# The last batch's padding-only chunks are left out of the row gathers of a graph kernel

## The chip, the cores and the metric

The kernel runs on one core of one Trainium2 chip. The time is the device time of one execution in microseconds, and less is better. The kernel before took 4333.85 us, the median of three runs (4334.01, 4333.85 and 4329.24 us).

## The reference, cut to what matters

Two graph layers are applied to 12,500 nodes with 128 features. There are 212,500 edges, sorted by destination node.

```python
h = relu(layernorm(x))                              # stage A
msg = relu(h[src] + edge_attr)                      # edge stage 0: h's rows by src
x = x + relu(((1 + eps) * h + segment_sum(msg, dst)) @ W1 + b1) @ W2 + b2   # stage B
h = relu(layernorm(x))
bf = ssp(ssp(exp(-gamma * (dist - mu)**2) @ W1 + b1) @ W2 + b2)  # made in edge stage 0
msg = h[src] * edge_attr * bf * cut(dist)           # edge stage 1: h's rows by src
x = x + ssp(segment_prod(msg, dst) @ W3 + b3)       # stage C
```

## The kernel before

**Tiling.** Nodes lie in 25 groups of 512. Edges lie in batches of B = 512, each made of T = 4 chunks of 128 edges, one edge to a partition. The number of batches is rounded up to a multiple of 104, which here gives NB = 416 (212,500 / 512 = 415.04). 415 batches hold 212,480 edges, so the last batch, number 415, holds 20 real edges, all in its first chunk. The rest of that chunk and its other three chunks are padding: source row 0, attribute 0, distance 0, and as destination the node behind the last one.

**The five stages.** Stage A normalises the rows and writes them to HBM (h0). Edge stage 0 runs over the 416 batches. Stage B runs over the 25 groups: two layers, a layer norm, and h1 written to HBM. Edge stage 1 runs again over the 416 batches. Stage C runs over the 25 groups and writes the output.

**The gathers.** GpSimd (POOL) issues for every batch four indirect DMAs, one for each chunk (`gather`, line 315). Each fetches 128 rows of 512 bytes of h0 or h1 at the indices in `src_i`. In edge stage 0 they land in a ring of 26 slots (`held`), in edge stage 1 in four buffers (`ga`). Each adds 16 to one of four semaphores when it has landed, so a full batch is worth 64; the function `fills` gives the count to wait for.

**Who waits for them in edge stage 0.** After the gathers of batch b, GpSimd's queue waits for those of b-1 and counts `rows_in` up (line 331); after the last batch it waits for that one too (line 333). VectorE waits for `rows_in`, adds the rows to the edge's attributes (line 782, `message`), builds a one-hot tile (line 216), multiplies the filter (line 787), and one step later adds the batch's window to the accumulator (line 768). ScalarE applies the ReLU (line 431). TensorE makes the window (line 527). When the last batch is filtered, SyncE writes its filter (line 262) and only then issues five loads of x by columns (line 279), whose first is waited for by stage B's first group (line 809). Stage B begins on TensorE (lines 560 and 565) when the last window is in the accumulator. GpSimd's first gather of edge stage 1 waits for all 25 writes of h1 (line 285), which SyncE issues.

**Who waits for them in edge stage 1.** In step s, ScalarE first copies the scan of batch s-3 (line 464), then waits for the gathers of batch s and scales each chunk's rows twice (lines 471 and 473). TensorE in step s turns batch s-1 (line 493, eight transposes), then the scan of batch s-2 (four transposes, the same line), then makes the window of batch s-3 (lines 593, 596, 599). VectorE multiplies the turned rows by the filtered edges (lines 867 and 868), scans them (line 872), and two steps on multiplies the window into the accumulator (line 855). Stage C starts on TensorE (line 610) after the last window. All queues are in program order, and the order is written out by hand.

Of the kernel before, what the change touches and what calls it, by code (L numbers as in the profile page):

```python
# [14 lines left out]
P = 128  # L15
T = 4
B = P * T
# [13 lines left out]
def fills(b, slot, ring, per):  # L31

    return per // ring * (b - slot) + per


def wait(engine, semaphore, count):

    if not isinstance(count, int) or count > 0:
        engine.wait_ge(semaphore, count)  # L39


def landed(n, slot, ring, per=16):

    return per * len(range(slot, n, ring))
# [14 lines left out]


def program(nc, x_rows, x_cols, src_t, dst_t, prev_t, next_t, dst_rows, base, dist_t, dist_rows,
            edge, mu, ident_in, iota_in, eps, W01, b01, W02, b02, W11, b11, W12, b12, W13, b13, out):
    NG = x_rows.shape[0]
    NB = edge.shape[0]
    NN = NG * B
# [9 lines left out]
    with ExitStack() as ctx:  # L75
# [6 lines left out]
        def sems(name, n):  # L82
            return [sem(f"{name}{i}") for i in range(n)]
# [99 lines left out]
        e_in, spread_in, g0_in, filt_out = sems("e_in", 4), sems("spread_in", 4), sems("g0_in", 4), sems("filt_out", 2)  # L183
# [8 lines left out]
        f_in, g1_in = (sems(n, 4) for n in ("f_in", "g1_in"))  # L192
# [26 lines left out]
        def in_edge_order(tile):  # L219

            return tile.rearrange("f (p t) -> f t p", t=T)

        def live(s, lag, n):
            return not isinstance(s, int) or 0 <= s - lag < n

        def logs(s, k):


            first = 0 if live(s, 0, NB) else B
            last = 2 * B if live(s, 2, NB) else B  # L230
            return pair[k][:, first:last]
# [5 lines left out]
        def x1_of(g):  # L237
            return x1[:, g * B:(g + 1) * B]

        @block.sync  # L240
        def _(sp):
            for s in range(NG + 7):
                if s == 1:
                    for tile, dram in first_consts:
                        sp.dma_start(tile, dram).then_inc(first_in, 16)
                if live(s, 0, NG):
                    wait(sp, a_norm, s - 7)
                    sp.dma_start(x_in[s % 8], x_rows[s]).then_inc(xa_in[s % 8], 16)
                if live(s, 7, NG):
                    j, k = s - 7, (s - 7) % 2  # L250
                    wait(sp, a_norm, j + 1)
                    sp.dma_start(h0_dram[j * B:(j + 1) * B, :].rearrange("(p t) f -> p (t f)", t=T),
                                 mb[k][:]).then_inc(h0_out[k], 16)
# [56 lines left out]
        @block.gpsimd  # L310
        def _(pool):
            def gather(tiles, b, table, landed_in):

                for t in range(T):
                    pool.indirect_dma_start(  # L315
                        out=tiles(b)[:, t * P:(t + 1) * P], out_offset=None, in_=table,
                        in_offset=bass.IndirectOffsetOnAxis(ap=src_i[:, b * T + t:b * T + t + 1], axis=0)).then_inc(landed_in[b % 4], 16)

            x_flat = x_rows.rearrange("g p (t f) -> (g p t) f", t=T)
            pool.dma_start(src_i[:], src_t).then_inc(src_in, 16)  # L320
            pool.wait_ge(src_in, 16)
            for b in range(NB):
                if b == PRE:
                    pool.wait_ge(a_norm, NG)
                    for k in range(2):
                        pool.wait_ge(h0_out[k], landed(NG, k, 2))
                wait(pool, added, b - RING + 1)
                gather(lambda b: held[:, b % RING * B:(b % RING + 1) * B], b, x_flat if b < PRE else h0_dram, g0_in)
                if b >= 1:
                    pool.wait_ge(g0_in[(b - 1) % 4], fills(b - 1, (b - 1) % 4, 4, 64))  # L330
                    pool.sem_inc(rows_in, 1)  # L331
            pool.wait_ge(g0_in[(NB - 1) % 4], fills(NB - 1, (NB - 1) % 4, 4, 64))
            pool.sem_inc(rows_in, 1)

            for g in range(NG):
                pool.wait_ge(b_hid, g + 1)
                nc.gpsimd.memset(acc[:, g * B + 1:(g + 1) * B + 1], 1.0).then_inc(acc_ones, 1)
            for k in range(2):
                pool.wait_ge(h1_out[k], landed(NG, k, 2))
            for b in range(NB):  # L340
                wait(pool, masked, b - 3)
                gather(lambda b: ga[b % 4], b, h1_dram, g1_in)

            for g in range(NG):
                pool.wait_ge(c_ssp, g + 1)
                nc.gpsimd.tensor_tensor(x1_of(g), top[g % 4], x1_of(g), ALU.add).then_inc(c_sum, 1)  # L346

        @block.scalar
        def _(act):
# [109 lines left out]
            def edges_1(s, u):  # L459
                if live(s, 3, NB):  # L460
                    b, k = s - 3, (u - 3) % 2
                    wait(act, scan_turned, b + 1)
                    wait(act, win1, b - 1)
                    nc.scalar.activation(scan_rows[k], bank[4 + k][:], ACT.Copy).then_inc(scan_copied, 1)
                if live(s, 0, NB):
                    k = u % 2
                    wait(act, g1_in[u], fills(s, u, 4, 64))
                    wait(act, h_turned, s - 1)
                    for t in range(T):
                        act.wait_ge(cuts_ready, 1)  # L470
                        nc.scalar.activation(start_rows[k][:, t * P:(t + 1) * P], ga[u][:, t * P:(t + 1) * P], ACT.Copy,  # L471
                                             scale=cut_start[:, bass.ds(s * T + t, 1)])
                        last = nc.scalar.activation(rest_rows[k][:, t * P:(t + 1) * P], ga[u][:, t * P:(t + 1) * P], ACT.Copy,  # L473
                                                    scale=cut_rest[:, bass.ds(s * T + t, 1)])
                    last.then_inc(masked, 1)

            act.wait_ge(b_norm, NG)
            for k in range(2):
                act.wait_ge(h1_out[k], landed(NG, k, 2))
            pipeline(act, NB, 3, edges_1)  # L480

            for g in range(NG):
# [469 lines left out]
```

## Time and profile before

| what | us |
|---|---|
| median of three runs | 4333.85 |
| the profiled execution | 4329.91 |
| its span, first to last instruction | 4328.1 |
| POOL busy | 3197.3 (74%) |
| PE busy | 3495.2 (81%) |
| VectorE (DVE) busy | 3193.7 (74%) |
| ScalarE (ACT) busy | 2951.2 (68%) |

Times of the trace are microseconds from the start of the span. An indirect DMA that stands under POOL is the time in which GpSimd works on its descriptors, not the transfer. The time of the transfer is seen in the chain of waits, where a DMA's entry runs from its issue to its landing. "issue" is time in which an engine waits for nothing that the profile shows. Edge stage 0's last gather is issued at 2095.87 us, the first gather of edge stage 1 at 2181.71 us, and its last at 4264.32 us.

### The profile page before, as it was taken

The page shows a single profiled execution, that of the slowest core. Times are in us where ns is not written, and L with a number is a line of the kernel's source. Part 1 is how long each engine was busy: PE and PEld are TensorE (multiplying, and loading weights), DVE is VectorE, ACT ScalarE, POOL GpSimd, SP SyncE. Part 2 cuts the span into 40 slices and gives each one's busy share as a digit, 9 for nine tenths or more (in the row PEclk, how much of TensorE's full clock was granted, in tenths as well). Part 3 has the DMA queues.
Part 4 walks back from the last instruction along what each step waited for, and adds up shares of the span by engine and source line. Part 5 has one row for each costly group of instructions (what it writes and reads, how often), then busy time and mean ns, then how long its engine had stood idle before and what let it go on. Part 6 is the DMA issues. An engine that isn't in the chain of part 4 may idle for free.

```text
span 4328.1 us, 81282 instructions
## 1 busy us (share of the span) xinstructions
PE 3495.2 (81%) x18246; PEld 2439.5 (56%) x18246; DVE 3193.7 (74%) x6016; ACT 2951.2 (68%) x6313; POOL 3197.3 (74%) x3383
## 2 busy tenths in 40 slices
PE   3899998898888888888857777777777777777776
PEld 1455554455444445454446666666666666666664
DVE  8899998888888888888765665565665665556566
ACT  7999987777777777777655555555555555555555
POOL 6777777777777777777367777777777777777776
PEclk9899999999999999999977777777777778777788
DMA  7677776666666666666533333333333333333333
GB/s 230 199 244 245 244 241 210 205 213 210 212 210 210 206 210 213 211 209 209 183 113 105 106 104 105 106 104 105 106 104 105 106 105 105 106 103 106 106 106 101
DMA packets 334534, 694.83 MB, mean 161 GB/s; under 512 B 79472, under 2 KB 80496, under 8 KB 333808
## 3 DMA queue, kind: packets, MB, share of 16 engines
q1 hardware_dynamic: 225648, 472.55, 32.6%
q0 software_dynamic: 106640, 219.17, 20.6%
q10 hardware_dynamic: 2160, 2.31, 0.2%
q14 instruction: 75, 0.61, 0.1%
q8 instruction: 11, 0.18, 0.0%
HBM read 565.01 MB, written 128.71 MB: 160 GB/s over the span
## 4 chain that ended last, share of the span: by engine, by line
POOL 57%; issue 26%; DMA 7%; DVE 6%; DVEq 2%; ACT 2%; PE 1%; POOLq 0%; SPq 0%; ACTq 0%
POOL work L315 36%; POOL held L315 20%; DMA held<-h,src_i 6%; DVE work L750 1%; DVEq L708 1%; DVE work L216 1%; DMA h<-message 1%; ACT message L369 1%; DVE message L782 1%; DVE work L787 1%; DVE stats L641 1%; ACT held L369 0%; POOL held L346 0%; DVEq L39 0%; DVE work L759 0%
## 5 line engine op out<-in xcount | busy, mean ns | idle before, releaser
L315 POOL DMA_INDIRECT work<-h,src_i x1664 | 1576.8, 948 | 520.5 <-issue 506.5
L315 POOL DMA_INDIRECT held<-h,src_i x1592 | 1502.3, 944 | 489.0 <-issue 456.0
L493 PE MATMUL bank<-ident,work 128*128 128x128 f32 x4992 | 977.4, 330 | 545.2 <-ACT message L473 544.1
L471 ACT ACTIVATE work<-work,cut_start 128x128 f32<-128x128 f32 x1664 | 648.5, 390 | 872.5 <-DMA work<-h,src_i 858.9
L493 PEld LDWEIGHTS bank<-ident,work 128*128 128x128 f32 x4992 | 724.7, 170 | 837.0 <-ACT message L473 426.4
L867 DVE TENSOR_TENSOR bank<-bank,work 128x512 f32<-128x512 f32 x416 | 290.9, 699 | 753.9 <-PE bank L493 739.0
L407 ACT ACTIVATE work<-work 128x1024 f32<-128x1024 f32 (+1 forms) x418 | 440.2, 1053 | 420.3 <-DVE work L759 418.2
L473 ACT ACTIVATE message<-work,cut_rest 128x128 f32<-128x128 f32 x1664 | 641.9, 386 | 0.0
L535 PE MATMUL bank<-work,ident 128*128 128x512 f32 x832 | 461.1, 636 | 151.7 <-DVE message L782 151.0
L527 PEld LDWEIGHTS bank<-work,message 128*128 128x128 f32 x3328 | 407.8, 191 | 301.8 <-ACT message L431 137.3
L599 PE MATMUL bank<-work 128*128 128x64 f32 x3328 | 544.7, 316 | 0.0
L872 DVE TENSOR_TENSOR_SCAN work<-work,bank 128x512 f32<-128x512 f32 x416 | 507.6, 1220 | 14.4
L759 DVE SCALAR_TENSOR_TENSOR work<-work,bank 128x1024 f32<-128x1024 f32 (+1 forms) x418 | 502.7, 1203 | 6.8 <-ACT work L414 4.3
L599 PEld LDWEIGHTS bank<-work 128*128 128x128 f32 x3328 | 499.1, 230 | 0.0
L517 PE MATMUL bank<-work,w 128*128 128x512 f32 x832 | 464.0, 641 | 41.4 <-DVE work L750 26.4
L782 DVE TENSOR_TENSOR message<-held,bank 128x512 f32<-128x512 f32 x416 | 283.8, 682 | 232.3 <-POOLq L331 212.4
L527 PE MATMUL bank<-work,message 128*128 128x64 f32 x3328 | 446.1, 277 | 7.0 <-DVE acc L768 6.0
L546 PE MATMUL bank<-work,w 128*128 128x512 f32 x832 | 429.2, 598 | 1.4 <-DVE work L754 1.4
L216 DVE TENSOR_TENSOR work<-bank,place 128x256 f32<-128x256 f32 x832 | 344.0, 413 | 62.7 <-PE bank L599 51.2
L493 PE MATMUL bank<-ident,message 128*128 128x128 f32 x1664 | 355.0, 354 | 0.0
L750 DVE SCALAR_TENSOR_TENSOR work<-bank,c11m,work 128x512 f32<-128x512 f32 x416 | 309.8, 745 | 9.4 <-issue 3.3
L754 DVE SCALAR_TENSOR_TENSOR work<-bank,c12m,work 128x512 f32<-128x512 f32 x416 | 307.7, 740 | 0.0
(97 smaller groups left out, 4075.4 us busy)
## 6 DMA issues: line engine op xcount, KB each, us to landing
work<-in_dist_rows SPq DMA_DIRECT2D x208, 512.0 KB
work<-in_edge SPq DMA_DIRECT2D x416, 256.0 KB
filtered_edges<-work SPq DMA_DIRECT2D x416, 256.0 KB
work<-filtered_edges SPq DMA_DIRECT2D x416, 256.0 KB
work<-h,src_i POOLq DMA_INDIRECT x1664
held<-h,src_i POOLq DMA_INDIRECT x1592
h<-message SPq DMA_DIRECT2D x50, 256.0 KB, 2.7
work<-in_x_rows SPq DMA_DIRECT2D x25, 256.0 KB, 4.6
```

What stands on the lines that cost most here:

```text
L315: pool.indirect_dma_start(out=tiles(b)[:, t * P:(t + 1) * P], out_offset=None, in_=table, in_offset=bass.IndirectOffsetOnAxis(ap=src_i[:, ...
L407: nc.scalar.activation(z, z, ACT.Ln, bias=0.5, scale=0.5).then_inc(log_pair, 1)
L471: nc.scalar.activation(start_rows[k][:, t * P:(t + 1) * P], ga[u][:, t * P:(t + 1) * P], ACT.Copy, scale=cut_start[:, bass.ds(s * T + t, 1)])
L473: last = nc.scalar.activation(rest_rows[k][:, t * P:(t + 1) * P], ga[u][:, t * P:(t + 1) * P], ACT.Copy, scale=cut_rest[:, bass.ds(s * T + ...
L493: last = nc.tensor.transpose(out_bank[:, t * P:(t + 1) * P], tile_of(t), ident[:])
L517: nc.tensor.matmul(bank[k][:], w11[:], basis[u // 2][:, k * B:(k + 1) * B], start=True, stop=True).then_inc(z1_done, 1)
L527: last = nc.tensor.matmul(bank[6][:, 0:WIDE], mb[k][:, t * P:(t + 1) * P], hot[k][:, t * WIDE:(t + 1) * WIDE], start=(t == 0), stop=(t == ...
L535: nc.tensor.matmul(bank[5][:], ident[:], eb[r], start=True, stop=True).then_inc(e_copied, 1)
L546: nc.tensor.matmul(bank[2 + k][:], w12[:], a1[k], start=True, stop=True).then_inc(z2_done, 1)
L599: last = nc.tensor.matmul(window, scan_rows[k][:, t * P:(t + 1) * P], hot[k][:, t * WIDE:(t + 1) * WIDE], start=False, stop=(t == T - 1))
L759: V.scalar_tensor_tensor(z, z, EXP_CAP, cap_column.to_broadcast([P, z.shape[1]]), ALU.min, ALU.min).then_inc(cap_pair, 1)
L872: V.tensor_tensor_scan(scan[k], rest[r], bank[k][:], 0.0, ALU.mult, ALU.add).then_inc(scanned, 1)
```

## The change

The host works out, from the shapes alone, how many chunks of the last batch hold a real edge: `last_chunks`, which is 1 here. Both edge stages gather only these chunks for batch NB - 1. The slots of the other three keep the rows of an earlier batch. The waits for that batch expect 16 for each chunk left out less. The engines still work on all four chunks of it, and nothing else is touched.

```diff
+        def chunks(b):
+            return last_chunks if b == NB - 1 else T
+
+        def gathered(b, slot):
+            count = fills(b, slot, 4, 16 * T)
+            return count - 16 * (T - last_chunks) if isinstance(b, int) and b == NB - 1 else count
...
             def gather(tiles, b, table, landed_in):
-                for t in range(T):
+                for t in range(chunks(b)):
...
                 if b >= 1:
-                    pool.wait_ge(g0_in[(b - 1) % 4], fills(b - 1, (b - 1) % 4, 4, 64))
+                    pool.wait_ge(g0_in[(b - 1) % 4], gathered(b - 1, (b - 1) % 4))
                     pool.sem_inc(rows_in, 1)
-            pool.wait_ge(g0_in[(NB - 1) % 4], fills(NB - 1, (NB - 1) % 4, 4, 64))
+            pool.wait_ge(g0_in[(NB - 1) % 4], gathered(NB - 1, (NB - 1) % 4))
...
                 if live(s, 0, NB):
                     k = u % 2
-                    wait(act, g1_in[u], fills(s, u, 4, 64))
+                    wait(act, g1_in[u], gathered(s, u))
...
+    last_chunks = min(T, max(1, -(-(n_edges - (batches - 1) * B) // P)))
```

## Rows read from the trace of the kernel before

**Rows 1.** The page's chain that ended last, shares of the span by engine

```profile
POOL 57%; issue 26%; DMA 7%; DVE 6%; DVEq 2%; ACT 2%; PE 1%; POOLq 0%; SPq 0%; ACTq 0%
```

**Rows 2.** Line 315's instructions: count, duration min/median/max in ns, first and last start

```profile
L315 POOL DMA_INDIRECT work<-h,src_i x1664: 940/944/2432, 2181.7 to 4264.3; - x185
L315 POOL DMA_INDIRECT held<-h,src_i x1592: 938/944/961, 105.8 to 2095.9; - x199
```

**Rows 3.** The chain in order of time: start, us, what

```profile
2095.87 5.48 DMA held<-h,src_i
...
2122.50 5.23 DMA h<-message
...
4264.32 5.09 DMA work<-h,src_i
```

**Rows 4.** Timeline, end of edge stage 1: start, us, instruction, idle before and releaser

```profile
4259.32 0.94 POOL L315 DMA_INDIRECT work<-h,src_i  x1 [0.30 <-issue]
...
4259.42 0.66 PE L493 MATMUL bank<-ident,work 128*128 128x128 f32 x4 [0.60 <-ACT message L473]
...
4260.55 0.70 DVE L867 TENSOR_TENSOR bank<-bank,work 128x512 f32<-128x512 f32 x1 [1.00 <-PE bank L493]
4260.57 0.94 POOL L315 DMA_INDIRECT work<-h,src_i  x1 [0.30 <-issue]
...
4261.88 0.40 ACT L471 ACTIVATE work<-work,cut_start 128x128 f32<-128x128 f32 x1 [2.04 <-DMA work<-h,src_i]
...
4264.23 0.58 ACT L464 ACTIVATE work<-bank 128x512 f32<-128x512 f32 x1
...
4267.31 1.43 PE L599 MATMUL bank<-work 128*128 128x64 f32 x8
...
4269.11 0.21 DVE L855 TENSOR_TENSOR acc<-acc,bank 128x64 f32 x1
4269.43 0.40 ACT L471 ACTIVATE work<-work,cut_start 128x128 f32<-128x128 f32 x1 [4.63 <-DMA work<-h,src_i]
...
4271.93 1.11 PE L493 MATMUL bank<-ident,work 128*128 128x128 f32 x4 [3.19 <-ACT message L473]
...
4273.94 0.70 DVE L867 TENSOR_TENSOR bank<-bank,work 128x512 f32<-128x512 f32 x1 [4.61 <-PE bank L493]
```

**Rows 5.** Queue of the gathers, 4240 to 4260 us, then 4262 to 4272 us

```profile
q0 software_dynamic: 530, 1.11, 19.8%
...
q0 software_dynamic: 128, 0.26, 40.4%
```

**Rows 6.** Timeline, end of edge stage 0 and start of stage B

```profile
2092.12 0.94 POOL L315 DMA_INDIRECT held<-h,src_i  x1 [0.30 <-issue]
...
2095.92 0.21 DVE L768 TENSOR_TENSOR acc<-acc,bank 128x64 f32 x1
...
2096.23 1.08 PE L527 MATMUL bank<-work,message 128*128 128x64 f32 x8
2101.42 0.69 DVE L782 TENSOR_TENSOR message<-held,bank 128x512 f32<-128x512 f32 x1 [5.29 <-POOLq L333]
...
2102.36 0.68 DVE L787 TENSOR_TENSOR work<-work,bank 128x512 f32<-128x512 f32 x1
...
2103.27 1.94 PE L527 MATMUL bank<-work,message 128*128 128x64 f32 x8 [5.96 <-DVE acc L768]
2103.44 4.04 SPq L279 DMA_DIRECT2D held<-in_x_cols  x5
...
2111.07 0.75 DVE L809 SCALAR_TENSOR_TENSOR held<-bank,c,held 128x512 f32<-128x512 f32 x1 [5.50 <-PE bank L565]
```

**Rows 7.** Line 279's loads, from issue to landing

```profile
DMA to landing us min/median/max: 6.5/11.5/15.6
```

**Rows 8.** Windows: us, PE, PEld, DVE, ACT, POOL busy (instructions), PEclk, DMA share, GB/s

```profile
4226.00:4236.00 10.00, 9.93 (x52) 8.85 (x51) 6.11 (x10) 5.85 (x18) 7.56 (x9) 0.50 0.41 106
...
4268.00:4270.00 2.00, 0.73 (x6) 0.60 (x5) 1.28 (x3) 0.57 (x2) 0.00 (x0) 0.99 0.00 0
```

## What I predict, and how it is worked out

> **What bounds the kernel now.** I read the chain that ended last first. POOL and "issue" hold 57% and 26% of it [rows 1], so something paces the kernel on GpSimd that its busy share of 74% hides. Line 315's own instructions come next: 1664 gathers of edge stage 1 and 1592 of edge stage 0 from h0, each 0.944 us in the median [rows 2]. The timeline shows what "issue" is: between two gathers 0.30 us pass in which nothing is waited for, so one starts every 1.25 us (4259.32, then 4260.57) [rows 4] and a batch takes 5.00 us. The others wait for rows: ScalarE sat idle for 2.04 us until the rows of batch 414 were there [rows 4]. So the pace of both edge stages is the issue of gathers, and what counts in taking six away is what stands behind the last one in each stage.
>
> Both ends look alike. The chain goes from the start of the last gather over its landing, 5.48 us in edge stage 0 and 5.09 us in edge stage 1 [rows 3], and then through the last batch's work on the other engines, with nothing beside it. After that a stage follows that cannot begin sooner.
>
> **What the change removes.** Three gathers in each stage, none of which carries an edge. Issue: 3 x 1.25 = 3.75 us in each [rows 4]. Nothing is added on any engine: the waits keep their number and wait for 48 less. The other engines do as much as before, on old rows.
>
> **How soon the one gather left lands.** This is the first unknown. The last gather of batch 414 was issued at 4259.32 and ScalarE began on it at 4261.88: 2.56 us [rows 4]. The last of batch 415 took 5.09. The difference has a place in the DMA rows. From 4240 to 4260 the gathers' queue moved 530 packets, of which half are the 4 KB ones that carry rows; 19.8% of 16 engines over 20 us is 63.4 us, or 0.24 us for each of 265. From 4262 to 4272 it moved 128, of them 64 large, in 40.4% of 160 us = 64.6 us, or 1.0 us each [rows 5]. The batches differ in one thing: the 492 padded slots of the last one all ask for row 0. So I read this as reads of one row that get in each other's way, and four such gathers that queue up. One alone, mostly padding too, should take the ordinary 2.56 us and one slow packet, 1.0 - 0.24: an estimate of 3.3 us. The bounds are 2.56 us (row of batch 414) and 5.48 us (no sooner than the last one does now).
>
> The Trainium skill (DMA: Bandwidth & Descriptors, "Anatomy of one DMA") puts a constant of about 2.0 us on every such DMA, setup and completion, that scales with nothing. By that rule 65 KB land equally soon wherever they stand, a shorter queue saves its issue time alone, and stage 0 would gain 3.75 us in place of the 5.3 below. Against it stands that 2.56 and 5.09 us are measured for gathers of equal size.
>
> **Edge stage 0.** The one gather is issued at 2092.12 [rows 6]. With 3.3 us it lands at 2095.4, and VectorE's message (line 782) can't start before line 768 of 2095.92 is over, at 2096.15. It started at 2101.42 [rows 6]. The gain there is 5.27 us. With 5.48 us it would land at 2097.60, and the gain be 3.8.
> Behind it two chains lead into stage B:
> - SyncE's: filter (line 787, 2102.36), then the x loads (2103.44) [rows 6], the first of which lands at least 6.5 us later [rows 7], at 2109.94. It moves by the same 5.27.
> - TensorE's: the last window ran 1.94 us at 2103.27 after 5.96 us of waiting; the one before it, behind a short wait, took 1.08 [rows 6]. With the wait mostly gone (it ends at 2097.31, and the next can start about 5.3 us before 2103.27, at 2098.0) the last one should take 1.08 too, and this chain is 6.1 us earlier.
> Stage B's first update (line 809) started at 2111.07, released by TensorE [rows 6]. It is then released by the x load, at 2104.7: 6.3 us earlier. Most of this extra 1.0 us should be lost again: a few groups on, the chain stands 5.23 us on a write of h1 [rows 3] that shares the DMA engines with those x loads, and they are only 5.27 us earlier. The rest of stage B hangs on engines alone, all equally earlier. I take 5.3 us as what reaches the first gather of edge stage 1; bounds 3.8 and 6.3.
>
> **Edge stage 1.** It starts 5.3 us earlier and keeps the pace of 1.25 us for each gather; times here are still those of before. The one gather is issued at 4260.57 and lands at 4263.9 (4263.1 to 4266.05). ScalarE is busy with batch 414 and the scan copy until 4264.23 + 0.58 = 4264.81 [rows 4]. It then scales batch 415, which took 4271.93 - 4269.43 = 2.50 us, until 4267.3. TensorE isn't free: it works without a gap until the end of line 599, 4267.31 + 1.43 = 4268.74 [rows 4]. So the turning of batch 415 begins at 4268.74 in place of 4271.93: 3.19 us. Even a landing at 4266.05 would put the end of the scaling at 4268.6, ahead of TensorE. The landing doesn't decide here; TensorE is what is late next.
> The turning itself gets shorter. From its start to line 867 it took 2.01 us (4271.93 to 4273.94), and one batch earlier 1.13 us (4259.42 to 4260.55) [rows 4]. The granted clock was 0.99 from 4268 to 4270 [rows 8], at the end of that unbroken work, and the 3.19 us of idleness behind that, which made the next turning slow, are gone. So line 867 starts at 4269.87, after line 855 (4269.11 + 0.21) is over: 4.07 us earlier. Scan, last windows and stage C follow it as before. I take 4.1 us. The lower bound is 3.2 (half clock as now); the upper, VectorE being free at 4269.32, is 4.6.
>
> The skill's page on the clock (TensorE: Matmul & The Clock Gate, Part 1) says that the clock follows how busy TensorE has lately been; by it the turn runs at 2.4 GHz and the gain is 4.1 us, and with the slow turn of before it is 3.2.
>
> **The sum.** 5.3 + 4.1 = 9.4 us. The profiled execution of 4329.91 us becomes 4320.5. It lies 3.9 us below the median of the runs, whose three values spread over 4.8 us, so I put the same gain on the median: 4333.85 - 9.4 = 4324.4 us. Bounds of the gain: 3.8 + 3.2 = 7.0 and 6.3 + 4.6 = 10.9.
>
> **The rivals.** What a measurement of this kernel can tell from no change is 0.2%, here 8.7 us, so the forecast lies only just beyond it.
> - The last gather is late for a reason that isn't the number of padded gathers, as the constant of the skill's page would have it, and the remaining one takes 5.1 to 5.5 us as well. Stage 0 then gains 3.8 us, stage 1 still 4.1: 7.9 us, 4326.0. For it: both ends show the long landing, and in both the queue also ends there. Against it: the packets of 1.0 us [rows 5]. Chance 0.2.
> - TensorE stays at its half clock in the last turn, and line 867 gains 3.2: total 8.5 us, 4325.3. For it: the clock is at 0.50 over whole stretches of this stage [rows 8]. Chance 0.12.
> - Stage 0's gain is swallowed in stage B by the writes of h1 and the table loads, and only stage 1's 4.1 us stay: 4329.8. For it: the wait of 5.23 us [rows 3]. Against it: the loads that it queues behind move too. Chance 0.13.
> - Slower. Between 4226 and 4236 us TensorE had the clock at 0.50 and was busy for 9.93 of 10.00 us, with 52 matmuls, two batches [rows 8]. At half clock it needs 4.97 us a batch against the gathers' 5.00. The shifted start of edge stage 1 meets other moments at which the clock changes; if TensorE then stayed at half clock and a batch took it over 5.00 us, it would set the pace: with 5.05 us a batch, 416 x 0.05 = 20.8 us more, less 9.4, is 4345. It decides only from that 5.00 on, and against it the rows show no batch that TensorE took over 5.00 us for. Chance 0.04.
> - That the change does nothing can't be: 212,500 - 415 x 512 = 20 edges, one chunk.
>
> **How the numbers follow.** The forecast (8.7 to 10.9 us gained) has 0.51, the rivals the rest. The predicted time is 4324.4. The runs before lie up to 4.6 us below their median and a new median can fall on either side, so the low end is 4329.24 - 10.9 = 4318.3. The high end takes in the third rival: 4330. Faster by over 0.2% is most of the forecast's 0.51 and, by the spread of the runs, some of the first two rivals: 0.53. Within 0.2%: 0.42. Slower: 0.05.
>
> **What would show it right or wrong.** Line 315's counts fall to 1661 and 1589. The landing in the chain behind the last gather of edge stage 0 reads some 3.3 us (right), or over 5 (first rival). Line 782's last start comes 4.0 us after the last gather's start, released by VectorE's own work or near it. From the last gather of stage 0 to the first of stage 1, 85.84 us before, there are 5.3 - 3.75 = 1.5 us less. In edge stage 1, line 464 stands directly ahead of the last scaling, and the last eight transposes follow line 599 without a gap and in about 1.1 us. From the last gather to the span's end, 63.8 us before, there are 0.3 us less. The forecast is wrong if stage 1's pace is another than 5.00 us a batch, or if line 809 starts less than 3.8 us earlier.

## The result, and the profile after

The kernel after took 4323.28 us in the median of nine runs (4316.70 to 4330.29), the one before in the same comparison 4334.87 us (4329.24 to 4338.29). The ratio is 0.9975, with a 95% interval of 0.9967 to 0.9984: 10.8 us less, between 6.9 and 14.3. A later comparison of the same two kernels gave 0.9981 (0.9972 to 0.9990), 8.2 us less. Forecast were 9.4 us.

The profiled execution took 4319.38 us, its span 4317.5 us. Line numbers behind the added functions are nine higher than before: the gathers are line 324, the message 791, stage B's first update 818, the scaling 480, the product after the turning 876, the windows of edge stage 1 608, stage C's first matmul 619. Its chain by engine, and line 324's instructions (as in [rows 1] and [rows 2]):

```profile
POOL 57%; issue 25%; DMA 8%; DVE 5%; ACT 2%; DVEq 2%; PE 1%; POOLq 0%; SPq 0%; ACTq 0%
...
L324 POOL DMA_INDIRECT work<-h,src_i x1661: 940/944/2441, 2174.5 to 4253.6; - x185
L324 POOL DMA_INDIRECT held<-h,src_i x1589: 938/944/962, 106.4 to 2090.3; - x199
```

Three gathers fewer in each stage, and the rest of the picture as it was. The chain in order of time (start, us, what) no longer runs through the last batch's gather at all, at either end. It goes through the last gather of batch 414, which lands after an ordinary 2.7 and 2.6 us. In edge stage 0 it then runs through TensorE, in edge stage 1 through the work of ScalarE, TensorE and VectorE on batches 414 and 415 (compare [rows 3]):

```profile
2089.07 2.68 DMA held<-h,src_i
...
2092.65 2.05 PE bank L544 x2
...
2097.61 1.96 PE bank L536 x8
...
4252.31 2.58 DMA work<-h,src_i
```

The timeline at the end of edge stage 0, the counterpart of [rows 6]. The columns are start, us, instruction, idle time before it and what ended it:

```profile
2090.32 0.94 POOL L324 DMA_INDIRECT held<-h,src_i  x1 [0.30 <-issue]
...
2092.65 2.05 PE L544 MATMUL bank<-work,ident 128*128 128x512 f32 x2 [1.51 <-DVE message L791]
...
2094.79 0.69 DVE L791 TENSOR_TENSOR message<-held,bank 128x512 f32<-128x512 f32 x1 [0.57 <-issue]
...
2096.81 2.63 SPq L288 DMA_DIRECT2D held<-in_x_cols  x5
...
2097.61 1.94 PE L536 MATMUL bank<-work,message 128*128 128x64 f32 x8 [0.46 <-issue]
...
2105.49 0.75 DVE L818 SCALAR_TENSOR_TENSOR held<-bank,c,held 128x512 f32<-128x512 f32 x1 [5.58 <-PE bank L574]
...
2174.54 2.44 POOL L324 DMA_INDIRECT work<-h,src_i  x1 [13.43 <-DMA h<-message]
```

And at the end of edge stage 1, the counterpart of [rows 4]:

```profile
4253.55 0.94 POOL L324 DMA_INDIRECT work<-h,src_i  x1 [0.30 <-issue]
...
4257.26 0.58 ACT L473 ACTIVATE work<-bank 128x512 f32<-128x512 f32 x1
...
4257.74 0.39 ACT L480 ACTIVATE work<-work,cut_start 128x128 f32<-128x128 f32 x1
...
4259.13 1.08 PE L608 MATMUL bank<-work 128*128 128x64 f32 x8
...
4260.23 0.66 PE L502 MATMUL bank<-ident,work 128*128 128x128 f32 x4
...
4261.44 0.69 DVE L876 TENSOR_TENSOR bank<-bank,work 128x512 f32<-128x512 f32 x1
...
4266.83 1.95 PE L608 MATMUL bank<-work 128*128 128x64 f32 x8
...
4269.19 6.08 PE L619 MATMUL bank<-acc,w 128*128 128x512 f32 x9 [0.41 <-DVE acc L864]
```

Where the 10.6 us between the two spans are is read from four marks: G0 and G1, the starts of the gather of batch 415's first chunk in edge stages 0 and 1; S1, the first gather of edge stage 1; and the end of the span.

| stretch, us | before | after | less |
|---|---|---|---|
| start to G0 | 2092.12 | 2090.32 | 1.80 |
| G0 to S1 (2181.71, 2174.54) | 89.59 | 84.22 | 5.37 |
| S1 to G1 (4260.57, 4253.55) | 2078.86 | 2079.01 | -0.15 |
| G1 to the end | 67.53 | 63.95 | 3.58 |

The change can act only in the second and the fourth stretch: 8.95 us. The first 1.80 us lie ahead of anything that it touches. G0 wanders from one execution to the next: it lay at 2095.56 us in another execution of this same kernel (e8 below). This is why single profiles of this kernel must be compared by such stretches and not by their spans. The stretches wander too, by 1 to 2 us where the program in them is the same (e1 and e2 below), so 5.37 and 3.58 us are two draws and not two constants.

### The profile page after: what moved, and what is told of

It reads as the page before. It is cut to its first block, busy times and chain, and to the rows that moved or that the text cites. A ratio compares the mean times of both kernels' runs of the same rounds, so it can differ in the third digit from the quotient of the medians.

```text
span 4317.5 us, 81276 instructions
## 1 busy us (share of the span) xinstructions
PE 3510.5 (81%) x18246; PEld 2450.8 (57%) x18246; DVE 3194.9 (74%) x6016; ACT 2951.2 (68%) x6313; POOL 3192.5 (74%) x3377
## 4 chain that ended last, share of the span: by engine, by line
POOL 57%; issue 25%; DMA 8%; DVE 5%; ACT 2%; DVEq 2%; PE 1%; POOLq 0%; SPq 0%; ACTq 0%
POOL work L324 36%; POOL held L324 20%; DMA held<-h,src_i 7%; DVE work L759 1%; DMA h<-message 1%; ACT message L378 1%; DVEq L717 1%; DVE work L216 1%; ACT held L378 1%; DVE stats L650 0%; DVE message L791 0%; POOL held L355 0%; DVEq L39 0%; DVE work L796 0%; DVEq L805 0%
## 5 line engine op out<-in xcount | busy, mean ns | idle before, releaser
L608 PE MATMUL bank<-work 128*128 128x64 f32 x3328 | 553.9, 320 | 0.0
L608 PEld LDWEIGHTS bank<-work 128*128 128x128 f32 x3328 | 508.0, 233 | 0.0
```

The lines of the kernel that those rows point to most:

```text
L608: last = nc.tensor.matmul(window, scan_rows[k][:, t * P:(t + 1) * P], hot[k][:, t * WIDE:(t + 1) * WIDE], start=False, stop=(t == T - 1))
```

## The experiments

The experiments test four claims: each edge stage ends with what the last gather releases, the two gains add up, the padded gathers were slow because all ask for one row, and with three of them gone the landing no longer decides anything. The rivals stand in each expectation. Every ratio below is to runs of the kernel before on the same chip. The marks of all profiles (us; "C" is the start of stage C's first matmul):

| kernel | G0 to S1 | G1 to C | C to end | ratio (95%) |
|---|---|---|---|---|
| before | 89.59 | 20.14 | 47.39 | |
| after | 84.22 | 15.64 | 48.31 | 0.9975 (0.9967 to 0.9984) |
| e1, change in stage 0 only | 83.37 | 20.83 | 48.63 | 0.9986 (0.9977 to 0.9995) |
| e2, change in stage 1 only | 88.25 | 16.68 | 48.37 | 0.9987 (0.9978 to 0.9996) |
| e3, before, spread rows | 84.40 | 20.18 | 48.76 | 0.9989 (0.9980 to 0.9998) |
| e4, after, spread rows | 84.62 | 16.79 | 48.39 | 0.9976 (0.9965 to 0.9986) |
| e6, short last batch | 83.51 | 13.23 | 48.79 | 0.9973 (0.9963 to 0.9984) |
| e7, unwaited gathers | 82.81 | 15.89 | 48.36 | 0.9980 (0.9971 to 0.9989) |
| e8, after again | 84.84 | 16.13 | 48.80 | 0.9981 (0.9972 to 0.9990) |
| e9, e6 with spread rows | 85.90 | 15.99 | 48.05 | 0.9967 (0.9955 to 0.9979) |

**e1 and e2, one stage each.** e1 gathers all four chunks again in edge stage 1, e2 in edge stage 0:

```diff
 e1
-                gather(lambda b: ga[b % 4], b, h1_dram, g1_in)
+                gather(lambda b: ga[b % 4], b, h1_dram, g1_in, T)
-                    wait(act, g1_in[u], gathered(s, u))
+                    wait(act, g1_in[u], fills(s, u, 4, 64))
```

> The three padding gathers are left out in edge stage 0 alone; edge stage 1 gathers all four chunks. The theory that both stages give: the marks of the kernel after show 5.4 us between its last gather of stage 0 and the first of stage 1, so the time falls by about 5.4 us (0.12%), from the gather of batch 415's first chunk to the first gather of edge stage 1 84.2 us as in the kernel after (89.6 in the one before), and the end from batch 415's first gather stays at 67.5 us. The rival that stage B swallows the gain: that distance stays at 89.6 us and the time falls by nothing.

> The three padding gathers are left out in edge stage 1 alone. The theory that both stages give: the time falls by 3.6 to 5.5 us (0.08 to 0.13%), the spread being TensorE's clock in stage C; 62 to 64 us from the gather of batch 415's only chunk to the end of the span, and 89.6 us across stage B as before. The rival that only stage 0 carries the gain: 67.5 us to the end, and no change of the time.

e1 took 4325.78 us and e2 4326.19 against 4331.17 us: by the ratios 6.1 and 5.6 us less. Each mark got shorter where its own stage was changed (e1: 83.37 us across stage B; e2: 65.05 to the end). Where nothing was changed the marks moved as well, by 1.9 us up (e1: 69.46 to the end, 67.53 in the kernel before) and by 1.3 us down (e2: 88.25 across stage B, 89.59 before). That is the spread of single profiles, wider than the expectations had it. Together the two ratios make 11.7 us, the whole change 8 to 11, with intervals of some 4 us on either side: the gains add as far as these can tell. Both rivals fall, that stage B swallows the first and that only the first counts, as neither interval reaches 1. One line of e1's timeline shows a release of stage B's first update that the profile of the kernel after doesn't have:

```profile
2105.82 1.41 DVE L818 SCALAR_TENSOR_TENSOR held<-bank,c,held 128x512 f32<-128x512 f32 x2 [5.61 <-DMA held<-in_x_cols]
```

Here it is the load of x, 12.72 us after G0 (2093.10); it was TensorE, and 18.95 us behind G0, in the kernel before.

**e3 and e4, other padding rows.** One line on the host, added to the kernel before (e3) and to the one after (e4):

```diff
     srcp = padded(src, edges, 0)
+    srcp[n_edges:] = np.arange(1, edges - n_edges + 1) * 25
```

> The kernel before, with all four gathers of the last batch, but the 492 padded slots ask for 492 different rows (25, 50, ... 12300) and not for row 0. The theory that reads of one row get in each other's way: the last gather lands 2.6 to 2.9 us after its start in both stages (5.5 and 5.1 us before), its 4 KB packets take 0.24 us and not 1.0, and the time falls by what the landings give, 2.5 us in each stage at most, 3 to 5 us in all (0.07 to 0.12%). The rival that the last gather is late because the queue ends there: 5.1 to 5.5 us again and no change.

> The kernel after, with its one gather of the last batch asking for different rows. The theory (what is late next is no longer the landing): the gather lands at 2.6 us, but VectorE's message in stage 0 waits for TensorE's copy of the edges and the scaling in stage 1 stands behind batch 414's on ScalarE, so the time is that of the kernel after within 1 us. The rival that the landing still decides: 1 to 2 us faster than the kernel after.

e3's chain has all four gathers at both ends, and the last lands as soon as any other (5.48 and 5.09 us in [rows 3]):

```profile
2094.62 2.59 DMA held<-h,src_i
...
4258.00 2.54 DMA work<-h,src_i
```

e3 took 4326.17 us, by the ratio 4.8 us less than the kernel before (0.9 to 8.7). So about half of the gain of the change, within that wide interval, is to be had without taking away a gather, and the rival that the last gather is late because the queue ends there is dead: the queue ends there in e3 too. By the marks e3's gain is all in edge stage 0, and there it is 5.19 us, over the 2.5 us at most that were expected: the message starts 2.89 us earlier behind G0 (6.41 in place of 9.30), line 809 3.71 us earlier, and stage B took 1.48 us less behind that. Against e2, whose edge stage 0 is that of the kernel before, it is 3.85 us. Its 84.40 us are also as short as the 84.22 of the kernel after, so the profiles don't show what leaving the gathers out adds to spreading their rows in edge stage 0; the ratios (0.9989 and 0.9976) show it for both stages together. In stage 1 the scaling started 6.30 us after G1 in place of 8.86, but TensorE ran every turning and window behind it at half clock (eight matmuls of line 599 in 1.95 us, four times) and C stayed at 20.18. The half clock of the prediction's second rival does therefore come at this place, in e3's execution if not in that of the kernel after.

e4's ratio of 0.9976 isn't to be told from that of the kernel after: with one gather left its landing decides nothing. In e4 the last message starts 3.80 us after G0 (2095.30, 2091.50) with different rows, in e1 3.84 us (2096.94, 2093.10) with one row. The one padded gather had therefore landed by then.

The records of the gathers' DMA queue say when. In the kernel before, the queue's last packet ends 5.16 and 4.80 us after the start of the last gather (edge stages 0 and 1), 0.3 us ahead of the landings of 5.48 and 5.09 us; in e3 it ends at 2.2 us, 0.3 to 0.4 us ahead of 2.59 and 2.54. Behind the one padded gather it ends at 3.0 us in both stages of the kernel after and of e8, and at 2.2 us in e4. With the same 0.3 us on top the one padded gather lands at an estimated 3.3 us, which is what the prediction put down, and its 16 large packets take 0.42 to 0.48 us each: more than the 0.23 to 0.26 us of spread rows, less than the 1.0 us of four such gathers together.

**e5 and e10, the dose.** The kernel before, with 32 batches in the middle given other source rows:

```diff
 e5
+    srcp[200 * B:232 * B] = 0
 e10
+    srcp[200 * B:232 * B] = np.arange(32 * B) % 16 * 700
```

In both, the messages of these batches are not the reference's.

> The kernel before, with the source index of the edges of batches 200 to 231 set to 0, so that these 32 batches, 128 gathers in each edge stage, read one row only; the messages of these edges are not the reference's. The theory that reads of one row get in each other's way and that such a gather takes the DMA engines longer than the 1.25 us in which the next is issued: in the kernel before the fourth such gather lands 2.5 us later than an ordinary one, some 0.8 us lost by each, so about 128 x 0.8 = 100 us more in each edge stage, 150 to 205 us in all. The rival that a padded gather only lands later but doesn't hold up the next ones: the time of the kernel before within 5 us.

> As e5 (the kernel before with batches 200 to 231 given other source rows, so that their messages are not the reference's), but the indices run through 16 rows (0, 700, ... 10500) and not one. The theory that the reads of one and the same row get in each other's way: with 16 rows they do so far less, the pace goes back to one gather each 1.25 us, and the time is that of the kernel before within 15 us. The rival that it takes widely spread rows: still 100 us or more above it, as e5's 141 us.

e5 took 4478.9 us against 4337.65: 141 us more (ratio 1.0328, 1.0309 to 1.0347) for 256 such gathers, 0.55 us each. That is below the 150 to 205 us expected, with 0.8 us each. The profile has it unevenly: G0 is 88.7 us later, 0.69 us for each gather of edge stage 0, and edge stage 1 is 55.7 us longer, 0.44 us each. The windows of e5 in both stages (columns as in [rows 8]):

```profile
1100.00:1150.00 50.00, 36.78 (x115) 19.45 (x113) 26.64 (x44) 22.81 (x30) 24.60 (x27) 0.79 1.01 127
...
3300.00:3350.00 50.00, 33.83 (x186) 29.93 (x187) 21.56 (x36) 21.24 (x65) 30.42 (x33) 0.60 0.95 70
```

In the first window the DMA engines are at 1.01 of their time and yet move 127 GB/s, and GpSimd has 27 gathers in 50 us, one in 1.85 us; in the second it has 33, one in 1.52 us. The gathers' queue from 1100 to 1150 us (packets, MB, share of the 16 engines' time) in e5 and in the kernel before:

```profile
q0 software_dynamic: 803, 1.63, 71.4%
...
q0 software_dynamic: 1288, 2.65, 23.0%
```

Half of the packets are large. That makes 1.42 us for a large one in e5 and 0.29 us in the kernel before. Its own last four padded gathers, with 1.0 us [rows 5], lie between. The same two windows of e10, where the reads run through 16 rows:

```profile
1100.00:1150.00 50.00, 43.59 (x175) 24.07 (x176) 42.09 (x70) 36.15 (x49) 37.81 (x41) 0.97 0.71 205
...
3300.00:3350.00 50.00, 35.37 (x250) 31.03 (x250) 30.17 (x51) 29.45 (x92) 37.81 (x41) 0.83 0.43 105
```

41 entries of GpSimd in 50 us, the ordinary pace, and a ratio of 1.0003 (0.9993 to 1.0013). It takes many reads of one row to slow the gathers down; reads of 16 rows in turn don't. They aren't quite free to the DMA engines: from 1100 to 1150 us the queue's 1285 packets hold 27.2% of their time, 0.34 us for a large one in place of 0.29, and the engines' share goes from 0.65 to 0.71 in the first window. The engines have that time to spare here. The 16 rows lie 700 rows apart; rows that are neighbours weren't tried.

**e7, gathers that nobody waits for.** In edge stage 1 the three padding gathers are issued again, behind the first, into an idle tile:

```diff
+            for t in range(last_chunks, T):
+                pool.indirect_dma_start(
+                    out=blocks[:, t * P:(t + 1) * P], out_offset=None, in_=h1_dram,
...
+            pool.wait_ge(spare_in, 16 * (T - last_chunks))
             for g in range(NG):
                 pool.wait_ge(c_ssp, g + 1)
```

> The kernel after, but in edge stage 1 the three padding gathers are issued behind the first one again, into a tile that nobody reads, and only GpSimd waits for them, before stage C. Theory: what was saved is the waiting for them, not GpSimd's 3.75 us; the scaling of batch 415 starts at 4.2 us after its first gather as in the kernel after, and the time is that of the kernel after within 1 us. Rival: the later gathers slow the first one, or their issue holds up something; 2 to 5 us slower than the kernel after.

Its timeline at the end of edge stage 1 (line 355 is the new gather, line 486 the scaling):

```profile
4251.95 0.94 POOL L325 DMA_INDIRECT work<-h,src_i  x1 [0.30 <-issue]
4253.20 0.95 POOL L355 DMA_INDIRECT blocks<-h,src_i  x1 [0.30 <-issue]
...
4256.16 0.39 ACT L486 ACTIVATE work<-work,cut_start 128x128 f32<-128x128 f32 x1
```

The scaling starts 4.21 us after G1, as in the kernel after (4.19), and C is 15.89 us behind it (15.64). The times are 4328.10 us and, for the kernel after beside it, 4328.08. GpSimd's 3.75 us of issue weren't what was saved, and the slow reads behind the first gather didn't hold it up. What was saved in edge stage 1 is the wait. No run does the same in edge stage 0.

**e8, the kernel after once more**, unchanged, for the draw of one execution:

> The kernel after once more, beside the others of this call. Theory: 9 to 11 us below the kernel before (0.21 to 0.26%). Its profile shows whether the half clock that TensorE had behind the last gather of edge stage 0 belongs to the change or to the draw of one execution: if it is the draw, the last window there (line 536) takes 1.08 us in some executions and 1.94 us in others.

Its timeline at the end of edge stage 0:

```profile
2095.56 0.94 POOL L324 DMA_INDIRECT held<-h,src_i  x1 [0.30 <-issue]
...
2099.39 0.68 DVE L791 TENSOR_TENSOR message<-held,bank 128x512 f32<-128x512 f32 x1
...
2101.23 1.08 PE L536 MATMUL bank<-work,message 128*128 128x64 f32 x8 [0.58 <-DVE acc L777]
...
2108.10 1.41 DVE L818 SCALAR_TENSOR_TENSOR held<-bank,c,held 128x512 f32<-128x512 f32 x2 [5.44 <-DMA held<-in_x_cols]
```

Its time came out a little lower than expected, 8.2 us below the kernel before (4.3 to 12.1). Its profile is of the same program as the one shown above and takes another path: the last window in 1.08 us, and stage B released by the load of x at 12.54 us behind G0, where the first profile had TensorE at 15.17. Edge stage 1 itself, from S1 to G1, took 2082.37 us here and 2079.01 there.

**e6 and e9, the rest of the last batch.** e6 lets the other engines work on one chunk of the last batch too, in some 15 places of this kind; e9 adds the line of e3:

```diff
-                    for t in range(T):
+                    for t in range(count(s)):
                         act.wait_ge(cuts_ready, 1)
...
-                    V.tensor_tensor_scan(scan[k], rest[r], bank[k][:], 0.0, ALU.mult, ALU.add).then_inc(scanned, 1)
+                    V.tensor_tensor_scan(scan[k][:, 0:n], rest[r][:, 0:n], bank[k][:, 0:n], 0.0, ALU.mult, ALU.add).then_inc(scanned, 1)
```

> The kernel after, with the other engines too working on only the first of the last batch's four chunks: message, ReLU, one-hot products, edge copy and turning in edge stage 0, scaling, turning, products, scan and window in edge stage 1. The theory that behind the last gather the work of batch 415 lies bare: 1.0 to 2 us less in edge stage 0 and 3 to 5 us less in edge stage 1 (scaling 2.5 us to 0.7, the turning 1.1 to 0.3, two products and the scan 2.6 to 0.9), 4 to 7 us faster than the kernel after. The rival that TensorE, with the batches before, decides both ends: within 1.5 us of the kernel after.

> The kernel after with the other engines on one chunk of the last batch (as in e6) and the padded slots asking for different rows (as in e3 and e4). Theory: e6 left the landing free of what stands ahead of it on ScalarE and TensorE, but the first gather lands before they are ready, so the different rows add nothing: 11 to 15 us below the kernel before (0.25 to 0.35%), within 1 us of e6. Rival: with the short last batch the landing of the one gather decides, and it is 1 to 2 us faster than e6.

e6 took 4325.05 us and the kernel after, beside it, 4328.08: 3.0 us less, and the two intervals overlap. Expected were 4 to 7 us, with a rival of at most 1.5: the measured 3.0 lies between, and the intervals decide for neither. In e6's profile C is 13.23 us behind G1, 2.4 less than in the kernel after, under the 3 to 5 us expected; TensorE had still to do the windows of batches 413 and 414 between. Across stage B it is 0.7 us less (83.51), under the 1 to 2 us. e9 has the best ratio of all, 0.9967: 14.3 us less than before (9.1 to 19.5; median 4317.24). Its single profile shows marks no better than those of the kernel after, and its interval overlaps e6's, so whether the spread rows add anything to e6 is open, and so is the rival in e9's expectation.

## Why the prediction was right, and where it wasn't

- **What bounds it.** Right. Edge stage 1 took 2079.01 us after and 2078.86 before from S1 to G1, 5.01 us a batch, and each stage's end paid separately (e1, e2).
- **Which wait.** Right: e7 shows that in edge stage 1 the wait for the padded gathers was the cost. For edge stage 0 it is argued from e1 and e3.
- **Why the landing was late.** Right, and by experiment: e3 brings it to 2.6 us with four gathers, e5 makes a large packet take 1.42 us, e10 shows that with 16 rows the loss of time is gone. The estimate of 3.3 us for the one gather left agrees with the queue's records (3.0 us to the last packet and 0.3 us). The first rival (0.2), in which the gather left takes 5.1 to 5.5 us too, falls. The Trainium skill (DMA: Bandwidth & Descriptors, "Anatomy of one DMA") puts a constant of about 2.0 us on every such DMA. The traces here don't agree with a constant: ordinary gathers land 2.5 to 2.7 us after their start, one padded gather at an estimated 3.3 us, and the fourth of four padded gathers of the same size at 5.1 and 5.5 us.
- **Message in stage 0.** Forecast at 4.03 us behind G0. It was 4.47 in the kernel after, and 3.84, 3.80, 3.76 and 3.83 in e1, e4, e7 and e8. The step named VectorE as what is late next, and in those four the message does start behind VectorE's own work, without a wait. In the profile after it waited 0.57 us, for which the profile names no engine; TensorE's copy of the edges (line 544), for which the message waits too, took 2.05 us at half clock in place of 1.10 and ended at 2094.70, 0.09 us ahead of it.
- **Last window and stage B's first update.** This step failed in the profile after. I had put the last window at 1.08 us and the first update 6.3 us earlier, released by the load of x. The window took 1.94 us and line 818 was released by TensorE, 15.17 us behind G0 in place of 18.95: 3.78 us earlier. The window of the trace around it (columns as in [rows 8]) has TensorE at work all the time at 1.2 GHz, the lower of its two levels:

```profile
2093.00:2096.00 3.00, 3.00 (x10) 1.86 (x10) 2.43 (x6) 0.66 (x2) 0.00 (x0) 0.50 0.23 87
```

  It had stood idle for 1.51 us before the copy. In e1 and e8 the step came out as written: 1.08 us, and the load of x 12.72 and 12.54 us behind G0, 6.2 and 6.4 us earlier. e4 went the same way (1.08 us, the load at 11.74), e7 the other (1.94 us, TensorE at 13.91). So the mechanism exists, but which of the two ends stage 0 is drawn anew in each execution, with TensorE's clock: the load in three of these five profiles, TensorE in two. I had counted on one clock.
- **What stage B gives back.** Forecast 1.0 us lost; the term has no fixed size. After, 1.59 us were gained on top (5.37 against 3.78), in e8 1.65 were lost (4.75 against 6.41), in e1 none (6.22 against 6.23). The sum of the two terms, 5.3, held better than either: 5.4, 4.8 and 6.2. Two errors of opposite sign made the first profile agree, and that was luck.
- **Edge stage 1.** The scaling begins straight behind the scan copy, 4.19 us behind G1; forecast 4.24. The turning was to begin 8.17 us behind G1 and began at 6.68 (line 608 ends at 4260.21), since it ran the turning and the window before at full clock. Line 876 starts 7.89 us behind G1, forecast 9.30, before 13.37: 5.5 us gained and not 4.1. e7 and e8 have 7.93 and 7.85; e2 and e4, where that earlier turning ran at half clock as in the kernel before, have 9.04 and 9.06, near the forecast. In the kernel after, TensorE had ended the turning 0.12 us ahead of line 876 (4261.32), and the chain has VectorE's own work directly ahead of it: the two are level there.
- **Behind line 876.** The last window, at half clock, took 1.95 us and not 1.08, and stage C's 48.31 us are 0.9 more than before. What is left is 3.6 us (forecast 4.1). The step "scan, last windows and stage C follow it as before" is the one that missed. It missed because the profile of the kernel before was the exception: its last window of 1.08 us stands against 1.95 in e1 and e3, which have all four gathers there, and in after, e2, e4, e7 and e8; and its 47.39 us behind C are the shortest of the ten profiles, whose others lie at 48.05 to 48.80. From line 876 to C it is 7.75 us in the kernel after and 6.77 in the kernel before, but 7.81 in e1. Nothing ties these 1.9 us to the change. Against e1 the end from G1 is 5.5 us shorter in the kernel after, not 3.6.
- **The other rivals.** The half clock in the last turn (0.12) didn't come in the kernel after, where it is 1.21 us from the start of the turning to line 876 (forecast 1.13, before 2.01); the clock cost its microsecond two steps later. That stage B swallows the gain (0.13) is refuted by e1. The slower case (0.04) did not come: no start of edge stage 1 made TensorE set the pace. From S1 to G1 eight of the ten profiles took 2078.86 to 2079.11 us. e1 took 2080.47 and e8 2082.37, and there it is the gathers themselves that are slower, 0.945 and 0.947 us in the median in place of 0.944.
- **The size.** 9.4 us forecast; 8.95 us in the two stretches of the profiles, 10.8 and 8.2 us in the two comparisons. Whether it is over or under 0.2% is still not settled by these: the bound of 8.7 us lies inside both intervals.

## What to carry to other kernels

Where one engine's issue sets the pace, work taken from its queue at the end of a stage is worth the wait for its landing and not only its issue time (in mid-stream it should be worth its issue time, which no run here tested); sum up only what is released by it, and measure between marks, not by spans. Take the marks of the kernel before from more than one profile: here its one profile had a last window and a stage C that no other profile repeated. Let padding slots of a gather ask for different rows: one row for all of them made gathers of 64 KB that follow each other cost the DMA engines 1.0 to 1.4 us a packet in place of 0.24 to 0.29, and with 16 rows in turn it was 0.34 us and no time was lost. A term that hangs on TensorE's clock should be carried with both its values.

## What I had not expected of the hardware

That so small a spread of rows is enough (16 rows: ratio 1.0003; one row: 1.0328). That TensorE, at full clock until then, was at half clock behind 1.51 us of idleness before line 544 in one execution (granted clock 1.00 from 2087 to 2090 us, 0.52 from 2092.0 to 2092.6), while in e8 it kept the full clock behind an idle stretch of 1.54 us before the same line. And that the start of the last batch in edge stage 0 lay anywhere from 2089.0 to 2095.6 us in ten profiles, though in all of them everything ahead of it is the same: these 6.6 us are half of what lies between the fastest and the slowest run of the kernel after (13.6 us). A part of it is the pace of GpSimd: in e8 each gather took 0.947 us in the median in place of 0.944 in both stages, which made edge stage 1 3.4 us longer than in the first profile of the same kernel. The same for edge stage 0 would be an estimated 3.4 of the 5.2 us by which its G0 was later; the rest is not explained.
